# A third block of sums laid differently around the last two node tiles of a graph-convolution layer

### What does this kernel compute?

```python
x = _layernorm(x + _L0_gnn_ref(x, edge_index, ...), axis=-1)   # GAT, GAT, concat @ Wu + bu
x = _layernorm(x + _L1_gnn_ref(x, W1, b1, W2, b2, edge_index), axis=-1)

def gcn_conv(x, W, b, src, dst, n_nodes):
    h = x @ W
    deg = segment_sum(ones, dst);  dinv = where(deg > 0, rsqrt(deg), 0)
    msgs = h[src] * (dinv[src] * dinv[dst])[:, None]
    return segment_sum(msgs, dst, num_segments=n_nodes) + b

h = relu(gcn_conv(x, W1, b1, src, dst, n))
out = gcn_conv(h, W2, b2, src, dst, n)
```

### Which lines change?

Block 2's ten node tiles are laid differently around the pairs of the last two node tiles. Before: tiles 0 to 7, pair 8, tile 8, pair 9, tile 9. After: tiles 0 to 4, pair 8, tile 5, pair 9, tiles 6 to 9. The matmuls are the same, and their operands and waits are too.

```diff
 X2 = 5
 LAG = 2
+HELD = 5
...
                 t.wait_ge(o_out, 2 * T)
-                for q in range(T - LAG):
+                for q in range(HELD):
                     sums(2, q)
-                for q in range(T - LAG, T):
-                    pair(q)
+                pair(T - 2)
+                sums(2, HELD)
+                pair(T - 1)
+                for q in range(HELD + 1, T):
                     sums(2, q)
                 for f in range(3, KD):
                     for q in range(T):
```

### Where does the old version spend its time?

The page is one execution under the profiler, slowest core; times in us unless marked ns, Lnnn a source line. Parts: engine busy times, 40 slices in busy tenths (PEclk is TensorE's granted clock), DMA queues, the critical chain, the costliest instruction groups (busy, mean ns, idle before and its releaser), DMA issues.

```text
span 807.0 us, 11730 instructions
## 1 busy us (share of the span) xinstructions
PE 771.1 (96%) x4215; PEld 645.5 (80%) x4215; DVE 578.3 (72%) x1133; ACT 321.2 (40%) x638; POOL 23.4 (3%) x38
## 2 busy tenths in 40 slices
PE   5999999999999989999999998899999999999997
PEld 4966666665665989999965788798789998889996
DVE  2599987886899999999689999794643332403554
ACT  4537666654533434343253555562203331301000
POOL 6100000000000010000000020000000000000000
PEclk9999999999989999999989999999999999999999
DMA  9400000000000132010000510100000003000121
GB/s 311 160 2 1 1 1 2 1 1 2 1 1 0 67 132 66 1 66 1 1 0 1 183 31 2 41 1 1 1 1 1 1 1 117 1 1 1 59 78 55
DMA packets 10672, 28.15 MB, mean 35 GB/s; under 512 B 675, under 2 KB 4079, under 8 KB 10100
## 3 DMA queue, kind: packets, MB, share of 16 engines
q1 hardware_dynamic: 10612, 27.36, 9.8%
HBM read 23.48 MB, written 3.88 MB: 34 GB/s over the span
## 4 chain that ended last, share of the span: by engine, by line
PE 82%; DVE 11%; ACT 3%; issue 2%; DMA 1%; SPq 1%; DVEq 0%; ACTq 0%
PE ps L1221 78%; DVE att L689 4%; DVE att L728 4%; PE ps L1320 1%; PE ps L1374 1%; DMA edges<-in_dst 1%; PE ps L1263 1%; DVE out L712 1%; ACT att L1053 0%; DVE h2x L712 0%; ACT uB L911 0%; DVE ylo_a L830 0%; ACT ctr L911 0%; PE ps L1508 0%; ACT xT L936 0%
## 5 line engine op out<-in xcount | busy, mean ns | idle before, releaser
L1221 PE MATMUL ps<-g,att 128*128 128x193 f32 x800 | 133.4, 328 | 3.2 <-DVE att L689 1.7
L1221 PEld LDWEIGHTS ps<-g,att 128*128 128x128 f32 x800 | 130.3, 190 | 6.1 <-DVE att L689 3.1
L1053 ACT ACTIVATE att<-att,ssrc 128x1250 f32<-128x1250 f32 x60 | 80.1, 1338 | 97.1 <-DVE att L728 96.9
L1221 PE MATMUL ps<-ctr,yhi 128*128 128x512 f32 x360 | 89.9, 357 | 1.8 <-DVE ylo_b L830 1.4
L728 DVE SCALAR_TENSOR_TENSOR att<-uB,s 128x1250 f32<-128x1250 f32 x60 | 90.6, 1514 | 0.0
L1221 PE MATMUL ps<-wp,xT 128*128 128x388 f32 x240 | 87.5, 502 | 0.8 <-ACT xT L936 0.8
L689 DVE SCALAR_TENSOR_TENSOR att<-att,ct 128x1250 f32<-128x1250 f32 x60 | 87.2, 1454 | 1.5 <-ACT att L1053 1.3
L830 DVE TENSOR_TENSOR ylo_a<-ps,yhi 128x512 fp32r<-128x512 f32 x24 | 15.4, 685 | 83.0 <-ACT yhi L911 83.0
L1221 PE MATMUL ps<-ctr,ylo_a 128*128 128x512 f32 (+1 forms) x288 | 71.1, 355 | 0.1
L1221 PEld LDWEIGHTS ps<-ctr,yhi 128*128 128x128 f32 x360 | 59.7, 188 | 12.6 <-DVE ylo_b L830 1.7
L1221 PEld LDWEIGHTS ps<-wp,xT 128*128 128x128 f32 x240 | 42.6, 190 | 24.8 <-issue 1.0
(11 more groups left out here) (250 smaller groups left out, 1369.1 us busy)
## 6 DMA issues: line engine op xcount, KB each, us to landing
uB<-u_dram SPq DMA_DIRECT2D x4, 1280.0 KB, 6.1
wux<-in_L_gnn_Wu SPq DMA_DIRECT2D x2, 2304.0 KB, 16.3
gw<-in_L_gnn_W SPq DMA_DIRECT2D x2, 2304.0 KB, 10.3
xs<-in_x SPq DMA_DIRECT2D x1, 3456.0 KB
out<-ybuf SPq DMA_DIRECT2D x9, 384.0 KB, 2.3
w<-in_L_gnn_W SPq DMA_DIRECT2D x2, 1152.0 KB, 6.9
w2x<-in_L_gnn_W SPq DMA_DIRECT2D x1, 576.0 KB, 7.6
wuo<-in_L_gnn_Wu SPq DMA_DIRECT2D x1, 576.0 KB
```

The lines of the kernel that those rows point to most:

```text
L1053: a.activation(at_, at_, ACT.Exp, bias=ssrc[:, h, q:q + 1]).then_inc(att_exp, 1)
L1221: return t.matmul(o, lhsT, rhs, start=start, stop=stop, **kw)
```

### What were the times without the change?

| | |
|---|---|
| time, median of 3 runs | 809.3 us (807.68 to 810.53) |
| profiled execution | 808.74 us, span 807.0 us |
| granted TensorE clock, mean | 0.984 of full speed |
| TensorE matmul busy (PE) | 771.1 us, 96% |
| TensorE weight load busy (PEld) | 645.5 us, 80% |
| VectorE busy (DVE) | 578.3 us, 72% |
| ScalarE busy (ACT) | 321.2 us, 40% |
| GpSimd busy (POOL) | 23.4 us, 3% |
| chain of work that ended last | PE 82%, DVE 11%, ACT 3%, issue 2% |

### What happened to the run time?

Change in run time: -0.34%.

| | before | after |
|---|---|---|
| median of 22 runs | 808.17 us (806.49 to 813.39) | 805.89 us (803.93 to 809.74) |
| ratio after/before | | 0.9966, 95% interval 0.9955 to 0.9977 |
| profiled execution | 808.74 us, span 807.0 us | 805.22 us, span 803.5 us |
| PE busy | 771.1 us | 769.4 us |
| granted clock, mean | 0.984 | 0.984 |

The kernel is faster by 0.34%, and the whole interval is on that side; it holds times 1.9 to 3.6 us shorter (0.0023 and 0.0045 of 808.17). The ratio is not the quotient of the two medians, which is 0.9972, or 0.28% less. The rest is read from the traces. The lines of the changed kernel that are named here stand one number higher (L1221 is now L1222).

What follows compares the result with a forecast made beforehand. The prediction took TensorE to set the pace where the change acts, apart from a 2.56 us wait for banks at block 3's opening. 809.3 - 2.56 = 806.7 us, range 805.0 to 808.7.

Steps and rivals of the forecast that it cites:

- The size of the standstill: At block 3's opening, two matmul groups start 3.73 us apart where two steps take 1.17: the stall costs 2.56 us.
- It is a wait for time: Behind the last pair, 24 matmuls (4.67 us) would stand against 3.8 us of emptying six pieces; the stall should vanish whole.
- How much was to spare: Between the last pair and block 3, 4.67 us of matmuls against 3.8 us of emptying would leave about 0.8 us.
- Nothing new is waited for: Pairs of tiles 8 and 9 would begin near 557.3 and 560.8, their low parts being ready at 552.85 and 555.73.
- The gain reaches the end: Behind the stall TensorE carries the chain unbroken from 570.75 to 801.24, so the 2.56 us should reach the end undiminished.
- The granted clock: In the unbroken stretch after the stall the clock might fall; 2.3 us per 1%, at twice that 811.4 us; slower 0.05.
- The time itself: Whole kernel: 806.7 us, 0.32% less than 809.3; faster 0.53, within 0.3% 0.42, slower 0.05.

### Why was the prediction right?

The change made the kernel faster by 0.34% (ratio 0.9966, interval 0.9955 to 0.9977; medians of 22 runs 805.89 us against 808.17 us) because TensorE no longer stands still for 2.56 us at the opening of feature block 3. Block 3 opens in PSUM banks 2, 3 and 4. Blocks 0 and 1 hold these until the last pair, which is their sums over the last node tile; ScalarE and VectorE then take 3.8 us to empty six pieces, and in the kernel before only 1.17 us of matmuls stood between the pair and block 3. Now 4.67 us stand there, taken from in front of the pair. This is the mechanism that the prediction gave, and the runs bear it out.

- **The size of the standstill.** The prediction read it as 2.56 us from the starts of two matmul groups (3.73 us where two steps take 1.17). Between two fixed points of the traces on either side, the last matmul of the update product and the last eviction, the kernel takes 252.23 us before and 249.67 us after: 2.56 us. The list of waits alone would have given 1.4 + 0.4 = 1.8 us. It counts idle time by the modelled ends of matmuls, and a matmul of 512 columns is shown 0.39 us long where the next one starts 0.23 us behind it; the distance between starts against the steady step gives the loss whole.
- **It is a wait for time, and it vanishes by the length of what stands behind the pair.** The prediction set the length of the matmuls behind the pair against the time of emptying. With two tiles behind the last pair the standstill was 1.40 us and the stretch between the fixed points 251.07 us; with one, as in the kernel before, it is 2.56 and 252.23; with four, as in the changed kernel, it is 0 and 249.67. Twelve matmuls more (2.33 us) behind the pair in the old order left 0.23 us of standstill and the stretch at 252.23: they were free. The same twelve in the changed kernel cost 2.34 us.
- **How much was to spare.** The forecast was about 0.8 us (4.67 less 3.8). In the changed kernel the sixth piece was out at 566.26, and block 3's third matmul, the first to need bank 4, started at 567.34: 1.1 us. Three tiles' worth behind the pair is not quite enough: the old order with twelve matmuls added has that (3.50 us), and 0.23 us of standstill were left. Three tiles of block 2 proper were not run.
- **Nothing new is waited for.** The price named was waiting for the messages of tiles 8 and 9, whose pairs now stand three node tiles (3.5 us of matmuls) earlier in TensorE's order. Their low parts were still ready 4.5 and 5.1 us ahead of the pairs (551.90 against 556.40, 554.78 against 559.89). With only tile 8's pair moved the kernel took 809.15 us against 808.31 us (ratio 1.0017, interval 0.9998 to 1.0037) and the stretch between the fixed points 252.23 us, as before: that half of the change gives nothing by itself. It lets the last pair follow at once.
- **The gain reaches the end.** TensorE carried the chain without a break for 230 us behind the standstill, and does so for 255 us now. The whole 2.56 us appear at the last eviction, so nothing on the way there waited for anything else.
- **The granted clock.** Its fall in the unbroken stretch was named as the way to the other side, put at 811.4 us (806.7 + 4.6 is 811.3). In the profiled execution it stayed at 1.00 (2.4 GHz) from 540 to 797 us, so the missing pause cost nothing.
- **The time itself.** 806.7 us was forecast and 805.89 measured. The forecast took 2.56 us from a median of three runs, 809.3; over 22 runs the kernel before has 808.17. That base was 1.1 us high, and the medians differ by 2.28 us where 2.56 were forecast, a difference well inside the scatter (the interval holds 1.9 to 3.6 us). Whether the change comes out beyond 0.3% was called nearly open, and it still is: the ratio says 0.34%, the two medians 0.28%, and the interval reaches from 0.23% to 0.45%.

The Trainium skill, "Perfetto Trace Analysis", section "Optimizing Tensor Performance", says that independent matmul groups should rotate through different PSUM banks, so that one group's emptying overlaps the next one's matmuls. The trace agrees: with 4.67 us of other matmuls behind the pair the 3.8 us of emptying were hidden, with 1.17 us they were not, though block 2 ran in other banks in both.

### What carries over to other kernels?

Where an accumulation must open in banks that another one has just left, compare the matmul time that stands between the two with the time in which the banks are emptied, and move independent sums from in front of the last group of the old one to behind it, as many as that time needs and its inputs' arrival allows. Size such a stall by the starts of matmul groups against their steady step, not by the idle time listed. For effects of a few us, cut both traces at fixed instructions on either side of the change: here the stretches agreed to 0.02 us with what was expected, where the times of the kernel before spread over 6.9 us.

### What did the runs show of the hardware?

Executions can differ ahead of the change by nearly as much as the change is worth. The last matmul of the update product started at 549.03 us before, 548.07 us after, and at 546.76 us in the kernel before with twelve matmuls added behind that point, though the instructions up to it are the same in all three. Where the 2.27 us between the first and the last of these arise can be read from instructions that both traces hold. Two of ScalarE's copies out of PSUM, the same two in each trace; the kernel before, then the one with twelve matmuls added:

```profile
402.76 0.49 ACT L911 ACTIVATE xs<-ps 128x384 f32<-128x384 f32 x1 [6.59 <-PE ps L1221]
...
454.27 0.49 ACT L911 ACTIVATE xs<-ps 128x384 f32<-128x384 f32 x1 [0.86 <-PE ps L1221]
```
```profile
401.14 0.49 ACT L911 ACTIVATE xs<-ps 128x384 f32<-128x384 f32 x1 [6.60 <-PE ps L1221]
...
451.75 0.49 ACT L911 ACTIVATE xs<-ps 128x384 f32<-128x384 f32 x1 [0.86 <-PE ps L1221]
```

The traces are 1.62 us apart at the first copy (1.64 us already at 93 us) and 2.52 us at the second; 0.25 us come back behind it. So the time arises in two stretches, and in both the granted clock differs. The same order, columns as before (stretch, length, busy us of each engine, PEclk, DMA share, GB/s):

```profile
0.00:20.00 20.00, 11.26 (x61) 8.20 (x61) 3.95 (x13) 10.02 (x28) 12.40 (x23) 0.93 0.95 310
400.00:440.00 40.00, 37.55 (x142) 24.53 (x141) 36.92 (x61) 16.95 (x66) 0.00 (x0) 0.91 0.00 1
```
```profile
0.00:20.00 20.00, 11.59 (x68) 9.81 (x69) 5.25 (x15) 10.12 (x28) 12.43 (x23) 1.00 0.95 312
400.00:440.00 40.00, 37.31 (x145) 23.91 (x144) 36.98 (x59) 17.80 (x68) 0.00 (x0) 0.96 0.00 1
```

In the kernel before, more of both stretches ran at the lower level of 1.2 GHz. The changed kernel fits this: its first 20 us were granted 0.91, and it is within 0.11 us of the kernel before at the first copy (402.87); 400 to 440 us were granted 0.96, and it is 0.79 us ahead at the second (453.48). That the clock alone makes these differences was not tested.

In the steady run of sums, groups of three matmuls with 512, 512 and 256 columns start 0.583 us apart, with a weight load of 0.19 us beside each matmul, at a granted clock of 1.00; the second matmul of a group starts 0.23 us behind the first. The Trainium skill, "TensorE: Matmul & The Clock Gate", section "Back-to-back issue gap", gives N / 2.4 + 2.5 ns as the gap of a matmul taken by itself at full clock, which makes an estimate of 0.541 us for the three; for a stream of weight loads and matmuls it gives about 131 ns each at N = 512. These float32r sums lie 0.04 us above the first and far above the second, and the measurement decides.
